# A decoder layer: the norm of y moved to the cross half, two more self copies on ScalarE, the norms of x1 and x2 applied by ScalarE

## The edit

The statistics and the norm of y of a later batch (i+2 in place of i+1) move from the self slot of iteration i+1 to VectorE's cross slot of iteration i; only the first batch keeps its place. The self copies of heads 2 and 6 go from VectorE to ScalarE. The norms of x1 and x2 are applied by ScalarE, as `rstd * x + shift`, one step later for x1 and at the same step for x2; GpSimd forms `shift = -mean * rstd` in two more operations. On TensorE the router's logits of step 2 come behind that step's part of the projection of q, where they came ahead of it.

```diff
--- before.py
+++ after.py
@@ -134,7 +134,7 @@
 
 def on_act(kind, h):
 
-    return h % 4 == 1 if kind == "cross" else h % 2 == 1
+    return h % 4 == 1 if kind == "cross" else (h % 2 == 1 or h in (2, 6))
 
 
 def copies_by(act, i, kind, h):
@@ -207,6 +207,8 @@
         mv = {k: sb(f"mv_{k}", [P, TT, 2]) for k in ("y", "x1", "x2")}
         vare = {k: sb(f"vare_{k}", [P, TT]) for k in ("y", "x1", "x2")}
         rstd = {k: sb(f"rstd_{k}", [P, TT]) for k in ("y", "x1", "x2")}
+        shift = {k: sb(f"shift_{k}", [P, TT]) for k in ("x1", "x2")}
+        turned_mean = {k: sb(f"turned_mean_{k}", [P, TT]) for k in ("x1", "x2")}
 
         pr = [sb(f"pr{p}", [P, TT * T]) for p in range(2)]
         pt = [sb(f"pt{p}", [P, TT * T]) for p in range(HG)]
@@ -262,6 +264,7 @@
         aggr = {k: sem(f"aggr_{k}") for k in ("y", "x1", "x2")}
         root = {k: sem(f"root_{k}") for k in ("y", "x1", "x2")}
         rooted = {k: sem(f"rooted_{k}") for k in ("y", "x1", "x2")}
+        shifted = {k: sem(f"shifted_{k}") for k in ("x1", "x2")}
         done = {k: sem(f"done_{k}") for k in ("y", "x1", "x2")}
         x1res_done = sem("x1res_done")
         mask_done = sem("mask_done")
@@ -587,8 +590,6 @@
                 if have["post"]:
                     if p == 0:
                         transpose_chunks(i, "x2t1", x2, 1)
-                    if p == 2:
-                        router_logits(i)
                     if p == 6:
                         turn_logits(i)
                 if have["qkv"]:
@@ -596,6 +597,9 @@
                         pe.wait_ge(y_split, (i + 2) * 2)
                     if p in (1, 2, 3):
                         projection(i, "q0", ((0, 1), (2,), (3,))[p - 1])
+                if p == 2 and have["post"]:
+                    router_logits(i)
+                if have["qkv"]:
                     if p in (3, 4, 5):
                         projection(i, "q1", ((0,), (1, 2), (3,))[p - 3])
                     if p in (5, 6, 7):
@@ -679,11 +683,11 @@
                 hold(dve, stat[k], b * TT + t + 1)
                 nc.vector.bn_aggr(mv[k][:, t, :], stats[k][:, t, :]).then_inc(aggr[k], 1)
 
-            def ln_apply(k, src, b):
-                dve.wait_ge(rooted[k], b + 1)
-                for t in range(TT):
-                    nc.vector.tensor_scalar(src[:, t, :], src[:, t, :], mv[k][:, t, 0:1], rstd[k][:, t:t + 1],
-                                            ALU.subtract, ALU.mult).then_inc(done[k], 1)
+            def ln_apply(k, src, b, t):
+                if t == 0:
+                    dve.wait_ge(rooted[k], b + 1)
+                nc.vector.tensor_scalar(src[:, t, :], src[:, t, :], mv[k][:, t, 0:1], rstd[k][:, t:t + 1],
+                                        ALU.subtract, ALU.mult).then_inc(done[k], 1)
 
             def low_part(i, name, dst, high):
                 dve.wait_ge(high_out, nth(i, name, lambda u: u[3] == "split") + 1)
@@ -727,18 +731,18 @@
                     ln_stats("x1", x1, i - 1, 1)
                 if p in (1, 2) and have["prep"]:
                     low_pair(i, "kx", p - 1, kp)
-                if p == 2 and has_use(i - 1, "wo1"):
-                    ln_apply("x1", x1, i - 1)
                 if p in (0, 4) and have["prep"]:
                     convert_mask(i, p // 4)
                 if p in (5, 6) and have["prep"]:
                     low_pair(i, "x1t", p - 5, xt)
-                if p in (3, 4) and have["qkv"]:
-                    if p == 3:
-                        dve.wait_ge(ld_x, 16 * (i + 2))
-                    ln_stats("y", xln, i + 1, p - 3)
-                if p == 7 and have["qkv"]:
-                    ln_apply("y", xln, i + 1)
+                if isinstance(i, int) and i == FIRST:
+                    if p in (3, 4):
+                        if p == 3:
+                            dve.wait_ge(ld_x, 16)
+                        ln_stats("y", xln, 0, p - 3)
+                    if p == 7:
+                        for t in range(TT):
+                            ln_apply("y", xln, 0, t)
                 if p == 8 and isinstance(i, int) and i == FIRST:
                     for n in range(4):
                         low_weights(n)
@@ -753,8 +757,6 @@
                 if p in (9, 11) and have["post"]:
                     was_emptied(dve, i, f"wox{(p - 9) // 2}")
                     ln_stats("x2", x2, i - 2, (p - 9) // 2)
-                if p == 13 and have["post"]:
-                    ln_apply("x2", x2, i - 2)
 
             def fill_second(i, p):
                 have = parts(i)
@@ -767,6 +769,12 @@
                     sum_logits(i)
                 if p in (8, 10) and have["qkv"]:
                     low_pair(i, "k", (p - 8) // 2, kp)
+                if p in (3, 5) and has_use(i + 1, "yt1"):
+                    if p == 3:
+                        dve.wait_ge(ld_x, 16 * (i + 3))
+                    ln_stats("y", xln, i + 2, (p - 3) // 2)
+                if p in (11, 12) and has_use(i + 1, "yt1"):
+                    ln_apply("y", xln, i + 2, p - 11)
                 if p == 13 and have["wo"]:
                     dve.wait_ge(ld_xres, 16 * (i + 1))
                     add_x1(i, 0)
@@ -855,8 +863,18 @@
             def pair_bank(name):
                 return bank(name)[:, :].rearrange("p (m q) -> p m q", m=2)
 
+            def ln_apply(k, src, b):
+                act.wait_ge(shifted[k], b + 1)
+                for t in range(TT):
+                    nc.scalar.activation(src[:, t, :], src[:, t, :], ACT.Identity, scale=rstd[k][:, t:t + 1],
+                                         bias=shift[k][:, t:t + 1]).then_inc(done[k], 1)
+
             def fill_first(i, p):
                 have = parts(i)
+                if p == 3 and has_use(i - 1, "wo1"):
+                    ln_apply("x1", x1, i - 1)
+                if p == 13 and have["post"]:
+                    ln_apply("x2", x2, i - 2)
                 if p in (1, 2) and have["prep"]:
                     if p == 1 and has_use(i - 1, "k1"):
                         all_stacked(act, "self", i + 1 if within(i, 0, B) else B)
@@ -949,6 +967,10 @@
                 nc.gpsimd.tensor_scalar(vare[k][:], mv[k][:, :, 1], EPS, 1.0, ALU.add, ALU.mult).then_inc(root[k], 1)
                 hold(pool, root[k], b + 1)
                 nc.gpsimd.tensor_tensor(rstd[k][:], vare[k][:], half[:], ALU.pow).then_inc(rooted[k], 1)
+                if k in shift:
+                    nc.gpsimd.tensor_scalar(turned_mean[k][:], mv[k][:, :, 0], -1.0, 1.0, ALU.mult, ALU.mult).then_inc(rooted[k], 1)
+                    hold(pool, rooted[k], 2 * b + 2)
+                    nc.gpsimd.tensor_tensor(shift[k][:], turned_mean[k][:], rstd[k][:], ALU.mult).then_inc(shifted[k], 1)
 
             def widen(i, kind, g):
                 n = heads_before(i, kind, HG) + g
@@ -979,8 +1001,8 @@
                     ln_root("x1", i - 1)
                 if have["self"]:
                     widen(i, "self", 0)
-                if have["qkv"]:
-                    ln_root("y", i + 1)
+                if isinstance(i, int) and i == FIRST:
+                    ln_root("y", 0)
                 if have["self"]:
                     widen(i, "self", 1)
                 if have["post"]:
@@ -1002,8 +1024,11 @@
                         last = nc.gpsimd.tensor_tensor(x1res[:, t, :], x1[:, t, :], bo[:], ALU.add)
                     last.then_inc(x1res_done, 1)
                 if have["cross"]:
-                    for g in range(G - 2):
-                        widen(i, "cross", g)
+                    widen(i, "cross", 0)
+                if has_use(i + 1, "yt1"):
+                    ln_root("y", i + 2)
+                if have["cross"]:
+                    widen(i, "cross", 1)
                 if have["wo"]:
                     hold(pool, ld_ctx, 16 * (i + 1))
                     filled(pool, i, "k1")
```

## The computation

```python
def self_attention(x):                      # 16 heads of 32, d = 512
    y = layernorm(x) with ln_w, ln_b
    q, k, v = y @ wq, y @ wk, y @ wv        # per head
    weights = softmax(q @ k.T / sqrt(32) + causal)
    return (weights @ v) @ wo + x
def cross_attention(ctx, x, mask):          # q from x, k and v from ctx
    energy = where(mask == 0, -1e20, (x Wq) @ (ctx Wk).T)
    return (softmax(energy / sqrt(512)) @ (ctx Wv)) @ Wo.T + bo
def ffn(x):                                 # 8 experts, 512 of 4096 tokens each
    route_prob = softmax(x @ Ws + bs).T
    route_vals, routes = top_k(route_prob, 512)
    h = gelu(x[routes] @ W1 + b1)
    return scatter_add((h @ W2 + b2) * route_vals)

x1 = layernorm(x + self_attention(x))       # x: (16, 256, 512) float32
x2 = layernorm(x1 + cross_attention(ctx, x1, mask))
out = layernorm(x2 + ffn(x2))               # these three norms have no weights
```

## Baseline

| | |
|---|---|
| median of 3 runs | 2123.5 us (2121.19 to 2125.22) |
| the profiled execution, its own time | 2124.68 us |
| its span in the profile | 2122.9 us |
| mean granted clock of TensorE | 0.963 |
| TensorE (PE) busy | 1918.6 us, 90% |
| VectorE (DVE) busy | 1312.7 us, 62% |
| ScalarE (ACT) busy | 1089.6 us, 51% |
| GpSimd (POOL) busy | 391.2 us, 18% |

### Profiler output for the unedited kernel

One profiled execution on the slowest core, in us unless ns is written; L12 is line 12 of the kernel. 1 busy time (PEld: TensorE's weight loads), 2 busy tenths in 40 slices (PEclk: granted clock), 3 DMA queues, 4 the chain that ended last, 5 costly groups with the idle time before them and its releaser, 6 DMA issues. The chain is left out here.

```text
span 2122.9 us, 41930 instructions
## 1 busy us (share of the span) xinstructions
PE 1918.6 (90%) x12543; PEld 1442.6 (68%) x12543; DVE 1312.7 (62%) x4062; ACT 1089.6 (51%) x3081; POOL 391.2 (18%) x486
## 2 busy tenths in 40 slices
PE   4899999999999999999999741799999999999995
PEld 3576777677667767766776520687878878787884
DVE  2467767777776777777777668345344443535366
ACT  2476666666656666666666430344434343444441
POOL 1112122222212121221221130001112010101143
PEclk8999999999999999999999865799999999999998
DMA  7456665756665666657566430124243342324184
GB/s 204 115 142 153 159 164 139 169 142 162 163 149 148 151 152 161 162 145 168 136 155 162 102 125 20 60 100 130 75 143 113 121 132 99 104 99 143 64 277 178
DMA packets 103997, 291.22 MB, mean 137 GB/s; under 512 B 22336, under 2 KB 28608, under 8 KB 95296
## 3 DMA queue, kind: packets, MB, share of 16 engines
q1 hardware_dynamic: 96640, 272.06, 47.5%
q0 software_dynamic: 7232, 17.83, 3.2%
HBM read 122.03 MB, written 33.55 MB: 73 GB/s over the span
## 5 line engine op out<-in xcount | busy, mean ns | idle before, releaser
L827 ACT ACTIVATE pr<-head,nmax 128x256 f32<-128x256 f32 (+1 forms) x1024 | 450.8, 452 | 200.5 <-DVE nmax L656 198.3
L420 PE MATMUL head<-ident,pr 128*128 128x128 f32 x1792 | 288.9, 278 | 29.1 <-ACT pr L827 28.7
L1543 ACT ACTIVATE h<-h,b1t 128x512 f32<-128x512 f32 x128 | 88.1, 688 | 404.8 <-PE h L1299 396.9
L1430 DVE TENSOR_TENSOR h_lo<-h,h_hi 128x512 fp32r<-128x512 f32 x128 | 88.7, 693 | 331.6 <-ACT h_hi L1547 331.6
L665 DVE COPY pt<-head 128x512 f32<-128x512 f32 (+1 forms) x320 | 202.7, 634 | 104.2 <-PE outT L436 102.9
L420 PEld LDWEIGHTS head<-ident,pr 128*128 128x128 f32 x1792 | 203.7, 141 | 52.6 <-ACT pr L827 47.9
L656 DVE CUSTOM_DVE_ANT_0 head<-head,maskb 128x256 f32<-128x256 f32 x512 | 206.9, 447 | 49.6 <-PE head L407 49.6
L827 ACT ACTIVATION_READ_ACCUMULATOR pr<-head,nmax 128x1 f32 x1024 | 212.0, 207 | 0.0
L1269 PE MATMUL y<-w_hi,h_hi 128*128 128x512 f32 x512 | 205.8, 402 | 1.6 <-DVE h_lo L1430 1.1
L656 DVE CUSTOM_DVE_ANT_0 head<-head,causal 128x128 f32<-128x128 f32 (+1 forms) x512 | 173.5, 379 | 49.4 <-PE head L407 25.8
L1299 PE MATMUL h<-fxt_hi,w_hi 128*128 128x512 f32 x512 | 201.1, 393 | 1.4 <-DVE fxt_lo L1419 1.4
(11 more groups left out here) (224 smaller groups left out, 3974.3 us busy)
## 6 DMA issues: line engine op xcount, KB each, us to landing
w1raw<-in_w SPq DMA_DIRECT2D x32, 1024.0 KB, 5.4
w2raw<-in_w SPq DMA_DIRECT2D x32, 1024.0 KB, 4.8
qs_self<-qp_hi SPq DMA_DIRECT2D x128, 128.0 KB, 2.4
qs_self<-qp_lo SPq DMA_DIRECT2D x128, 128.0 KB, 2.4
ks_self<-kp_hi SPq DMA_DIRECT2D x128, 128.0 KB, 2.4
ks_self<-kp_lo SPq DMA_DIRECT2D x128, 128.0 KB, 2.4
ks_cross<-kp_hi SPq DMA_DIRECT2D x128, 128.0 KB, 2.4
ks_cross<-kp_lo SPq DMA_DIRECT2D x128, 128.0 KB, 2.4
```

The costliest lines, as they stand in the source:

```text
L420: last = nc.tensor.transpose(hb[h % HG][:, col:col + P], pr[h % 2][:, t * T + k * P:t * T + (k + 1) * P], ident[:])
L827: last = nc.scalar.activation(pr[h % 2][:, t * T:t * T + w], hb[h % HG][:, t * T:t * T + w], ACT.Exp, scale=-1.0, bias=nmax[:, h, t:t + 1] ...
L1430: nc.vector.tensor_tensor(hp[f % 2][1][:], h[:, :], hp[f % 2][0][:].bitcast(F32), ALU.subtract).then_inc(h_split, 1)
L1543: nc.scalar.activation(h[:, :], hps[f % 2][:, :], ACT.Gelu_apprx_tanh, bias=b1t[:, e, f:f + 1]).then_inc(gelu, 1)
```

## Expected

TensorE, busy 1082.42 of 1140 us in attention, left about 58 us of waits to win; nearly all of 7.4, about 8 of 12.0 and 3 of 26.3 made about 18 us over some 15 batches: 2106 us, range 2086 to 2123.

## Measured

Run time stayed within half a per cent, down by 0.24%.

The changed kernel takes 2117.1 us (median of 11 runs, 2115.19 to 2120.18) against 2122.97 us before (median of 11 runs, 2118.41 to 2125.22). The ratio is 0.9976 with a 95% interval of 0.9966 to 0.9985: faster by some 6 us, where 17 were forecast. The executions that were profiled took 2124.68 and 2115.19 us, near the two far ends of these spreads.

What follows compares the result with a forecast made beforehand.

Steps and rivals of the forecast that it cites:

- three terms: Waits of TensorE in attention: router's logits nearly all of 7.4 us, scores about 8 of 12.0, transposes 3 of 26.3.
- This term: Router's logits waiting for ScalarE's copy of x2: nearly all of 7.4 us goes, a part of a projection standing ahead.
- The step that failed: Scores' matmuls waiting 12.0 us for VectorE's copies of the probabilities: about 8 us of it to go.
- The other step that failed: Transposes of the probabilities waiting 26.3 us for ScalarE's exponentials, behind VectorE's row maximum: 3 us won, net of ScalarE's new work.
- The loads of the quarter of a batch: First quarter, 15.90 us: over 3 us leave VectorE's 13.46 busy us; ScalarE's 9.35 become about 11.5.
- The way to a slower kernel that the prediction named: Two norm applications, 1.4 us between exponentials, delay transposes 0.6 us each, twice a batch: 18 us, 2134 us; slower: chance 0.13.
- ScalarE's norm of 512 elements: ScalarE's application of a norm with scale and bias per row: some 0.7 us for each 512 elements.
- The rest: Statistics and norm of y fit VectorE's cross half, busy 10.00 of 16.20 us; GpSimd's two extra operations have time to spare.

## Looking back

### Why the prediction was wrong in size

The time fell inside the range of 2086 to 2123 us and on the forecast side, but the gain is about 6 us where 17 were forecast, and it comes from one of three terms. That the time went the way that was forecast is the work of that one term. A batch is one round of self and cross attention; a step below is the time from TensorE's transposes of one head's probabilities to those of the next head.

**The main cause of the measured gain is the router's logits, which TensorE now takes behind a part of the projection of q**, a move that the title does not name. In the kernel before, TensorE waited 0.51 us in each batch for ScalarE's copy of x2; with that move alone, and every norm and copy left as before, the kernel took 2115.93 us, as fast as the full change (2117.1). With everything but that move it took 2125.44 us. The kernel before, measured beside these two, took 2122.49. This term was sized at nearly all of 7.4 us, and it held: the move alone gave 6.6 us.

**The step that failed: of the 12.0 us that the scores waited for VectorE's copies, about 8 were to be won.** All 12.0 left the list of waits, and nothing was won: the step of self attention from head 3 to head 4, where that wait stood, took 2.55 us before and 2.59 after. Behind that wait stood another that ended 0.2 us later, the exponential of head 4 (copy done at 621.04 us, exponential at 621.24). The list names only the one for which TensorE stood still; the other ran out behind a matmul. Moving the two copies alone, with all else as before, showed it: the 12.0 us vanished, 13.4 us came up behind the exponentials, and the time was 2122.1 us, where 2123.03 was measured beside it for the kernel before. The step itself shrank by 0.13 of the 0.80 us, to 2.42, some 2 us in 15 batches; a later step gave that back, where in 8 of 13 batches VectorE's norm of x2 took some 2.4 us in place of 0.99, beside a cast and a subtraction of GpSimd.

**The other step that failed: 3 us were to be won behind the exponentials, net of ScalarE's new work.** Those waits grew by 16 us, from 26.3 to 42.3. The row maximum did come sooner, as argued, but ScalarE now has the copy of head 2 and the two norm instructions of x1 ahead of the exponential of head 4: TensorE waits 0.95 us there in every batch. With the norm of x1 cut to one column of 512, the step fell from 2.59 to 1.73 us and the kernel took 2105.9 us. With only the copy of head 2 given back to VectorE, which then had time for it, the step took 2.21 us and the kernel 2110.37. And with the norm back on VectorE, the rest as changed, the step took 2.41 us and the kernel 2114.98: the norm stood ahead of that exponential before, through the row maximum, and stands there after, directly. The loads of the quarter of a batch came out nearly as forecast (VectorE's 13.46 us of 15.90 fell by 3.0, and ScalarE's 9.35 rose to 11.22, with 11.5 forecast). What such a sum does not see is the order of the work between two exponentials, and that settled the time here.

The way to a slower kernel that the prediction named, the norms on ScalarE holding up the transposes by 0.6 us each twice a batch, 18 us in all, came true once a batch, for x1 together with the copy of head 2, with 0.95 us. Those 16 us more in the list cost hardly anything, since most of them took the place of the 12.0 us at the same step, which grew by 0.04 us. The norm of x2 cost nothing: the steps 12 to 15 around it are as long as before.

ScalarE's norm of 512 elements was taken as 0.7 us, from the 0.57 us for 256 elements of another instruction with scale and bias per row. It measured 0.82 us, and the pair holds the engine for 1.43. The Trainium skill, "ScalarE: Activation LUTs", section "What ACT_TABLE_LOAD costs", gives 186 ns and 0.833 ns per element, with about 93 ns more for each operand that is a pointer to one value per row, and an overlap of about 93 ns between neighbours. An estimate from that page is 186 + 2 x 93 + 512 x 0.833 = 798 ns for one and 2 x 798 - 2 x 93 = 1.41 us until the next may start; the trace agrees, with 821 ns and 1.43 us.

The rest held. The statistics and norm of y fit into the half of the batch with cross attention: VectorE's third quarter, with the first of the two statistics, went from 10.00 to 10.73 us of 16.20, the next 17.00 us, with the second and the norm, from 11.94 to 12.96, and no step of cross attention but the router's changed by more than 0.01 us. GpSimd had time: the shift of x1 was ready at 611.58 us, and ScalarE took it up at 614.06.

### What to carry to other kernels

Before a wait is counted as gain, look for the next thing that the same engine needs and when that ends: a wait is worth only the distance to it, here 0.13 of 0.80 us. Sums of a list of waits mislead too: from 60 to 1200 us the main rows of the heads' transposes, scores and weighted sums and of the router's logits add up to 48.4 us before (26.3 + 12.0 + 7.4 + 2.5 + 0.2) and to 48.4 after (42.3 + 0.6 + 3.5 + 2.0), while a batch became 0.65 us shorter; the starts of the same matmul from step to step show what moved. And work taken off a busy engine has to land in a gap of the other, not ahead of the very operation whose input it was holding up.

### What the runs showed of the hardware

Of ScalarE's instruction with scale and bias per row, a large part does not go with the elements: 128x512 took 0.82 us, but 128x1 still took 0.41 (the median of 32; the shortest 0.38), and the pair of them held the engine for 0.56 us. And the same norm is quicker on VectorE, whose instruction for 512 elements took 0.54 us in most cases (the median for x1 and x2 before), so that moving it to ScalarE made it 1.5 times as long.

That VectorE instruction does not always take 0.54 us. Where GpSimd's cast of 128x512 elements (0.61 us) and the start of its subtraction (1.27 us) ran beside it, it took 0.83 to 0.90 us, six times in the kernel before; where the subtraction overlapped it by 1.22 us it took 1.50, in the kernel with the two copies alone moved. So a small shift in time of the one or the other can make a step longer: 2.18 to 2.23 us there in place of 1.93.
